# Attention logits made head by head, segment softmax with two long scans and one carry

## The edit

The exponent of the decay is made by ACT in the first turn of the loop. The penalties at the borders of nodes (`pen`, now bfloat16) are made by DVE ahead of the first unit, from destinations that ACT's queue loads in the block before the loop. The logits are made head by head, with the distance scaled on ACT, in an order in which PE reads its 128 columns without a staging copy. Turned units are evicted by ACT, with four PSUM tiles in turn. There is one scan each way; both carries go through PE in one step and are applied with two masks, made by ACT from a second load of the destinations, in four pieces. The exponential is taken in the eviction of the units turned back.

Lines removed are mostly left out; they stand in the kernel above.

```diff
--- before.py
+++ after.py
 BIG = 1e30
+FAR = 2.0 ** 100
...
@@ -1935,7 +1936,7 @@
-def edges_relational(net, kvm, q3_parts, m_parts, met, v_rows):
+def edges_relational(net, kvm, q3_parts, m_parts, met, v_rows, dec, dec_rows, dst, pen, ends, weight):
...
+        small = n.sb("small", [P, 6, H])
+        edge_dst = n.sb("edge_dst", [P, 2])
+        apart = n.sb("apart", [P, 3])
...
         with nc.Block() as block:
...
+                eng.memset(edge_dst[:, :], -1.0).then_inc(edged, 1)
...
+            @block.scalar
+            def _(eng):
+                for c in range(CH):
+                    eng.dma_start(dst[c * H:(c + 1) * H, :], bc(chunks[c:c + 1, :], [H, CE])).then_inc(dst_in, 16)
+                eng.wait_ge(edged, 1)
+                for c in range(1, CH):
+                    eng.dma_start(edge_dst[c * H:(c + 1) * H, 0:1], bc(chunks[c - 1:c, last:CE], [H, 1])).then_inc(dst_in, 16)
+                for c in range(CH - 1):
+                    eng.dma_start(edge_dst[c * H:(c + 1) * H, 1:2], bc(chunks[c + 1:c + 2, 0:1], [H, 1])).then_inc(dst_in, 16)
+                eng.dma_start(dec[:, :, :].rearrange("p t h -> p (t h)"), dec_rows).then_inc(dec_in, 16)
+                eng.wait_ge(small_in, 48)
+                eng.activation(small[:, 3, :], small[:, 1, :], ACT.Exp, scale=-1.0).then_inc(small_exp, 1)
...
+                for c, name in enumerate(("decay_scale", "logit_alpha", "hyp_beta")):
+                    eng.dma_start(small[:, c, :], everywhere(dram["L3_gnn_" + name], H)).then_inc(small_in, 16)
...
                 split(eng, steps, rel[:, :], cut2[:, 0, :], cut2[:, 1, :], cut2[:, 2, :])
+                eng.wait_ge(small_exp, 1)
+                steps = Steps(eng, small_done)
+                steps.done(eng.tensor_scalar(small[:, 3, :], small[:, 3, :], 1.0, None, ALU.add))
+                steps.settle()
+                steps.done(eng.reciprocal(small[:, 4, :], small[:, 3, :]))
+                steps.settle()
+                steps.done(eng.tensor_scalar(small[:, 5, :], small[:, 4, :], 1.0, None, ALU.subtract))
+                steps.done(eng.tensor_scalar(weight[:, 0, :], small[:, 4, :], 1.0 / DH ** 0.5, None, ALU.mult))
+                steps.settle()
+                eng.tensor_tensor(weight[:, 1, :], small[:, 5, :], small[:, 2, :], ALU.mult)
         with nc.Block() as block:
...
                 for b in range(3):
                     build_turned(net, eng, 0, b, places, places_in, pt, pt_in, q_in)
+                steps = Steps(eng, penned)
+                eng.wait_ge(dst_in, 16 * (3 * CH - 2))
+                steps.done(eng.tensor_tensor(pen[:, 1:CE], dst[:, 1:CE], dst[:, 0:last], ALU.not_equal))
+                steps.done(eng.tensor_tensor(apart[:, 2:3], dst[:, 0:1], dst[:, last:CE], ALU.not_equal))
...
+                steps.settle()
+                steps.done(eng.tensor_scalar(pen[:, 1:CE], pen[:, 1:CE], -BIG, None, ALU.mult))
+                steps.done(eng.tensor_scalar(apart[:, :], apart[:, :], -BIG, None, ALU.mult))
+                steps.settle()
+                steps.done(eng.tensor_copy(pen[:, 0:1], apart[:, 0:1]))
...
+                steps.done(eng.tensor_scalar(ends[:, 4:5], dst[:, 0:1], FAR, None, ALU.mult))
+                steps.done(eng.tensor_scalar(ends[:, 5:6], dst[:, last:CE], -FAR, None, ALU.mult))
+                steps.done(eng.tensor_scalar(ends[:, 2:4], apart[:, 0:2], apart[:, 2:3], None, ALU.add))
+                steps.settle()
                 for i, final in rolling(eng, last_turn(net, eng)):
                     units = look_up_units(net, eng, i)
...
@@ -2070,6 +2121,13 @@
                         eng.activation(mk, mk, ACT.Square).then_inc(squared[s], 1)
                         eng.dma_start(v_rows[bass.ds(units[b] * UNIT, UNIT), :].rearrange("(p k) d -> p k d", k=K4),
                                       ks[:, s, :, D:2 * D]).then_inc(v_out[s], 16)
+                        if isinstance(i, int) and b == 4:
+                            eng.wait_ge(dec_in, 16)
+                            eng.activation(dec[:, :, :], dec[:, :, :], ACT.Tanh).then_inc(bent, 1)
+                        if isinstance(i, int) and b >= 6:
+                            eng.wait_ge(bent, 1)
+                            for h in range((b - 6) * H // 2, (b - 5) * H // 2):
+                                eng.activation(dec[:, :, h:h + 1], dec[:, :, h:h + 1], ACT.Exp, scale=small[:, 0, h:h + 1]).then_inc(decayed, 1)
...
-def logits(net, met, dot, dec, dec_rows):
...
+def logits(net, met, dot, weight, dst, dst_in):
...
+        dist = n.sb("dist", [P, NU * K4])
+        far = n.sb("far", [P, H // 2, NU * K4])
+        act, used = n.sem("act"), n.sem("used")
+        chunks = net.dst_rows.rearrange("(c e) -> c e", c=CH)
+        by_chunk = dot[:, :, :].rearrange("p t h -> p (t h)").rearrange("p (x c h) -> p x c h", c=CH, h=H)
         with nc.Block() as block:
+            @block.scalar
+            def _(eng):
+                eng.activation(dist[:, :], met[:, :, H:H + 1].rearrange("p t o -> p (t o)"), ACT.Sqrt).then_inc(act, 1)
+                eng.wait_ge(act, 1)
+                for h in range(H):
+                    if h >= H // 2:
+                        eng.wait_ge(used, h - H // 2 + 1)
+                    eng.activation(far[:, h % (H // 2), :], dist[:, :], ACT.Copy, scale=weight[:, 1, h:h + 1]).then_inc(act, 1)
+            @block.vector
+            def _(eng):
+                for h in range(H):
+                    eng.wait_ge(act, h + 2)
+                    eng.scalar_tensor_tensor(out=by_chunk[:, :, :, h], in0=met[:, :, h].rearrange("p (c x) -> p x c", c=CH), scalar=weight[:, 0, h:h + 1],
+                                             in1=far[:, h % (H // 2), :].rearrange("p (c x) -> p x c", c=CH), op0=ALU.mult, op1=ALU.add).then_inc(used, 1)
             @block.sync
             def _(eng):
...
+                for c in range(CH):
+                    eng.dma_start(dst[c * H:(c + 1) * H, :], bc(chunks[c:c + 1, :], [H, CE])).then_inc(dst_in, 16)
+def segment_softmax(net, dot, dec, lt, run, pen, ends, masks, dst, dst_in):
+    nc = net.nc
     n = net.scope("sm_")
     last = CE - 1
+    PIECES = [(0, 4), (4, 7), (7, 10), (10, CU)]
+    TR = 4
+    piece_of = [p for p, (lo, hi) in enumerate(PIECES) for _ in range(lo, hi)]
     with n:
...
+        pair = n.sb("pair", [P, 4])
+        rows = n.sb("rows", [1, 4, P])
+        states = n.sb("states", [1, 2, P])
+        carried = n.sb("carried", [1, 2, P])
+        reach = n.sb("reach", [P, 2])
+        turned = [n.ps(f"turned{t}", [P, K4, P]) for t in range(TR)]
+        flat, spread = n.ps("flat", [1, 4, P]), n.ps("spread", [P, 2])
+        decayed, turned_s, placed = (n.sem(s) for s in ("decayed", "turned_s", "placed"))
         view = dot[:, :, :].rearrange("p (c j k) h -> p c j k h", c=CH, k=K4)
...
+        by_chunk = dot[:, :, :].rearrange("p t h -> p (t h)").rearrange("p (x c h) -> p x c h", c=CH, h=H)
+        rows_of_chunks = dot[:, :, :].rearrange("p t h -> p (t h)").rearrange("p (x q) -> p x q", q=P)
+        dec_by_chunk = dec[:, :, :].rearrange("p (c x) h -> p x c h", c=CH)
         with nc.Block() as block:
             @block.vector
             def _(eng):
...
+                for lo, hi in PIECES:
+                    part = slice(lo * K4, hi * K4)
+                    eng.tensor_tensor(by_chunk[:, part], by_chunk[:, part], dec_by_chunk[:, part], ALU.mult).then_inc(decayed, 1)
+            @block.tensor
+            def _(eng):
+                for j in range(CU):
+                    eng.wait_ge(decayed, piece_of[j] + 1)
+                    if j >= TR:
+                        eng.wait_ge(placed, j - TR + 1)
+                    for k in range(K4):
+                        mm = eng.transpose(turned[j % TR][:, k, :], rows_of_chunks[:, j * K4 + k, :], net.ident[:, :])
+                    mm.then_inc(turned_s, 1)
+            @block.scalar
+            def _(eng):
+                for j in range(CU):
+                    eng.wait_ge(turned_s, j + 1)
+                    eng.activation(lt[:, j * UNIT:(j + 1) * UNIT].rearrange("p (q k) -> p k q", k=K4), turned[j % TR][:, :, :], ACT.Copy).then_inc(placed, 1)
+        dve, flat_in, spread_in, subtracted, turned_b = (n.sem(s) for s in ("dve", "flat_in", "spread_in", "subtracted", "turned_b"))
+        evicted, masked = n.sem("evicted"), n.sem("masked")
+        best = run
         with nc.Block() as block:
             @block.vector
             def _(eng):
-                steps = Steps(eng, dve2)
-                steps.done(eng.tensor_tensor_scan(run[:, :], pen[:, 0:CE], lt[:, :], start[:, 0:1], ALU.add, ALU.max))
+                steps = Steps(eng, dve)
+                steps.done(eng.tensor_tensor_scan(run, pen[:, 0:CE], lt, -BIG, ALU.add, ALU.max))
+                steps.done(eng.tensor_copy(pair[:, 0:1], ends[:, 2:3]))
+                steps.done(eng.tensor_copy(pair[:, 2:3], ends[:, 3:4]))
+                steps.done(eng.memset(carried[:, :, :], -BIG))
```

(185 more changed lines are left out.)

8 lines of the change are left out of this document (removed).

## The computation

```python
euclid = jnp.sum(q_dst * k_src, axis=-1) / np.float32(np.sqrt(DH))
...
decay_raw = jnp.tanh(jax.nn.relu(dec_in @ Wd1 + bd1) @ Wd2 + bd2)
decay = jnp.exp(decay_scale[None, :] * decay_raw)
euclid = euclid * decay
...
man_dist = jnp.linalg.norm(m[src] - m[dst], axis=-1)[:, None]
hyp = -hyp_beta[None, :] * man_dist * decay
alpha = jax.nn.sigmoid(logit_alpha)[None, :]
logits = alpha * euclid + (1.0 - alpha) * hyp
seg_max = jax.ops.segment_max(logits, dst, num_segments=n)
ex = jnp.exp(logits - seg_max[dst])
denom = jax.ops.segment_sum(ex, dst, num_segments=n)
attn = ex / denom[dst]
agg = jax.ops.segment_sum(v_src * attn[..., None], dst, num_segments=n).reshape(n, D)
```

## Baseline

| what | number |
|---|---|
| profiled execution, its time / its span | 7639.0 us / 7637.3 us |
| busy PE, DVE, ACT, POOL | 4148.9, 4480.4, 665.2, 4511.5 us |
| gather of the loop, `l_ks<-kvm` (POOL, x832) | 788.0 us busy, 947 ns each |
| an element-wise DVE pass over 128x6656 (`d_dot`, `sm_pen`, `sm_lt`) | 7.09 us |
| an ACT pass over 128x6656 (`e_dec`, `sm_lt`) | 5.75 us |
| DVE eviction of a turned unit, 128x512 (`sm_lt<-sm_turned`) | 1.06 us, with 1.41 us idle before it |
| turning back, from the first copy to the last | 6804.64 to 6845.8 us |
| load of `e_dec`, 3.4 MB on the SP queue | 11.6 us to landing, 285 GB/s |
| load of `sm_best`, 3.4 MB in 16 broadcasts | 64 GB/s |

### Profiler output for the unedited kernel

One profiled execution on the slowest core, in us unless ns is written; L12 is line 12 of the kernel. 1 busy time (PEld: TensorE's weight loads), 2 busy tenths in 40 slices (PEclk: granted clock), 3 DMA queues, 4 the chain that ended last, 5 costly groups with the idle time before them and its releaser, 6 DMA issues. The chain is left out here.

```text
span 7637.3 us, 117495 instructions
## 1 busy us (share of the span) xinstructions
PE 4148.9 (54%) x26407; PEld 3388.2 (44%) x26407; DVE 4480.4 (59%) x13238; ACT 665.2 (9%) x1645; POOL 4511.5 (59%) x4790
## 2 busy tenths in 40 slices
PE   1457777712222235555536666766366666219965
PEld 0256666612222235545434555552255555207744
DVE  7733333353323335555557777775687787559967
ACT  0011111100000000000001000002111111101112
POOL 0067777747777766776735777760277777205622
PEclk9955555555555557777868888886688888659977
DMA  2032222235555545555525555550499999504410
GB/s 61 18 113 52 53 52 53 55 102 149 148 150 150 148 129 155 161 154 156 161 69 166 149 149 148 147 130 5 147 292 291 291 292 291 127 8 125 124 45 13
DMA packets 954096, 998.71 MB, mean 131 GB/s; under 512 B 402155, under 2 KB 715700, under 8 KB 953580
## 3 DMA queue, kind: packets, MB, share of 16 engines
q1 hardware_dynamic: 663683, 490.72, 24.5%
q0 software_dynamic: 173296, 438.96, 19.4%
q10 hardware_dynamic: 117024, 68.06, 2.9%
HBM read 816.09 MB, written 181.12 MB: 131 GB/s over the span
## 5 line engine op out<-in xcount | busy, mean ns | idle before, releaser
L1156 DVE TENSOR_SCALAR l_hot<-iota,rel 128x128 f32<-128x128 f32 x3328 | 778.0, 302 | 874.2 <-PE l_sums L1341 674.3
L1126 POOL DMA_INDIRECT l_xs<-x,l_idx x832 | 809.2, 973 | 351.6 <-issue 225.3
L1126 POOL DMA_INDIRECT l_msg<-hs,l_idx x832 | 845.6, 1016 | 289.3 <-issue 211.8
L1126 POOL DMA_INDIRECT l_kvs<-kv,l_idx x832 | 806.3, 969 | 283.3 <-issue 222.4
L801 POOL DMA_INDIRECT sorted_rows<-l_rows,l_to_i x832 | 807.4, 970 | 267.4 <-issue 220.5
L1126 POOL DMA_INDIRECT l_ks<-kvm,l_idx x832 | 788.0, 947 | 268.3 <-issue 207.4
L851 PE MATMUL l_q<-l_slab,l_pt 128*128 128x128 bf16 x2496 | 303.7, 311 | 772.4 <-DVE l_pt L747 769.0
L997 PE MATMUL l_backs<-l_low,l_back 128*128 128x128 f32 x2080 | 395.3, 348 | 570.2 <-DVE l_low L962 570.2
L2088 PE MATMUL l_q<-l_slab,l_pt 128*128 128x256 bf16 x2496 | 421.5, 312 | 374.6 <-DVE e_met L2050 373.1
L851 PEld LDWEIGHTS l_q<-l_slab,l_pt 128*128 128x128 bf16 x2496 | 249.0, 144 | 827.2 <-DVE l_pt L747 538.5
L997 PEld LDWEIGHTS l_backs<-l_low,l_back 128*128 128x128 f32 x2080 | 336.1, 246 | 626.8 <-DVE l_low L962 626.8
(11 more groups left out here) (400 smaller groups left out, 8553.3 us busy)
## 6 DMA issues: line engine op xcount, KB each, us to landing
l_ea<-in_ea SPq DMA_DIRECT2D x416, 256.0 KB, 2.8
l_places<-rel_rows SPq DMA_DIRECT2D x624, 128.0 KB, 3.5
l_back<-sorted_rows SPq DMA_DIRECT2D x260, 264.0 KB, 3.3
v_rows<-l_ks ACTq DMA_DIRECT2D x208, 256.0 KB
l_v<-v_rows SPq DMA_DIRECT2D x208, 256.0 KB
l_slab<-q_parts SPq DMA_DIRECT2D x416, 96.0 KB
l_slab<-x_parts SPq DMA_DIRECT2D x208, 96.0 KB, 3.4
l_slab<-m_parts SPq DMA_DIRECT2D x208, 96.0 KB
```

The source lines that it names most:

```text
L1126: return eng.indirect_dma_start(out=out, out_offset=None, in_=table, in_offset=bass.IndirectOffsetOnAxis(ap=idx, axis=0))
L1156: made = eng.tensor_scalar(hot[:, slot(b), k, :], net.iota[:, :], place, None, ALU.is_equal)
```

## Timing with the edit

Faster: a run takes 1.5% less time than it did.

The kernel after takes 7521.09 us (median, 7517.2 to 7528.6); the kernel before took 7640.93 us beside it. The ratio is 0.9845, with a 95% interval of 0.9826 to 0.9864. The profiled execution after has a span of 7521.4 us, before 7637.3 us.

The account below looks back on a forecast made before the run. It saw the 284 us stretch from logits to clearing, where little else runs, as lying on the path: 183 us off, less 48 us lost at the loop's start, net about 135 us; 7497 us, range 7468 to 7535.

Parts of the forecast that it names:

- The gain, forecast at 183 us: Stretch from the start of the logits to the clearing of the accumulators, 284 us before: 180 to 185 us come off.
- the new stretch at 95 to 105 us: Logits to clearing after the change, summed from logits, decay and turning, scans, carry, masked passes and block ends.
- the logits: First part of the stretch: square root, then eight heads of 832 elements at the 7.1 us rate, about 14 us.
- scans and carry: Softmax part of the stretch: two scans 28 us and the carry 5, with the masks ready nearly level with the scans.
- turning: Decay and turning in the stretch, with evictions on ACT: about 18 us.
- the rest: End of the stretch: three passes in four pieces 22 us, the last units and block ends 8.
- The loss ahead of the loop, forecast at 45 us: Loop start: first unit released at about 5567, only four slots filled ahead by gathers, so some 45 us lost.
- 66 us: Destination load moved ahead of the loop: again about 66 us, to 5550, its queue blocking the issuer, here ACT.
- 13 us of penalties: DVE's making of the penalties after the destination load and before the first unit, about 13 us.
- Tanh and the exponentials in the first turn, forecast at 3 us: Work added to the loop's first turn, claimed to cost perhaps 3 us more.

## Looking back

### Why the prediction was near, and where it missed

The forecast was 7497 us, with a range of 7468 to 7535; the kernel takes 7521.09 us.

**The gain, forecast at 183 us, is 184.9 us.** This is the main cause of the outcome: the chain of whole-tile work between the loop and the weighted sums, from the start of the logits to the clearing of the accumulators, shrank from 284.1 to 99.2 us. The traces split it by stage, from one start to the next; these lines of the kernel before stand at the edges:

```profile
6576.26 5.75 ACT L2130 ACTIVATE e_dec<-e_dec 128x6656 f32<-128x6656 f32 x1 [20.93 <-DMA e_dec<-dec_rows]
...
6590.02 7.08 DVE L2150 TENSOR_TENSOR d_dot<-e_met,lg_small 128x6656 f32<-128x6656 f32 x1
...
6730.49 14.08 DVE L2270 TENSOR_TENSOR_SCAN sm_run<-sm_pen,sm_start,sm_lt 128x6656 f32<-128x6656 f32 x1 [11.44 <-PEq L2242]
...
6791.35 7.09 DVE L2286 TENSOR_TENSOR sm_lt<-sm_lt,sm_best 128x6656 f32<-128x6656 f32 x1
```

- Logits fell from 57.0 to 19.6 us. The first 26.8 us before, up to 6590.02, went to the decay's load, its tanh and its scaling, which the change moved ahead of the loop and into it.
- Turning, with the wait for the destinations, fell from 66.5 to 16.0 us; the penalties at the borders of nodes, 11.1 us, left the stretch.
- Scans and carries fell from 93.5 to 36.0 us: four scans of 14.0 us and two trips through DRAM, 18.6 us each from scan to scan, became two scans, a carry of 4.4 us through PE and 3.0 us of waiting for the masks.
- The rest up to the clearing fell from 56.0 to 27.6 us.

Part of the gain is not arithmetic: with only the destination load of the old kernel issued earlier, its stretch fell to 255.1 us, so 29 of the 185 us were a wait for that load. The other parts are read from the two traces; no run has them one by one.

The forecast put the new stretch at 95 to 105 us, which leaves 179 to 189 us to come off, not quite the 180 to 185 it wrote. That 183 came out so close is in part luck, as single terms missed both ways: the logits took 19.6 us for 14, because the eight passes, one for each head, over strided elements were put at the contiguous rate, 7.1 us, and took 14.8 (a pass of the same kind over contiguous 128x2048 took 2.35 us, which is 0.95 us for the 832 elements of a head, by an estimate, against 1.85); scans and carry took 36.0 for 33; turning took 2 us less than forecast, and the rest 27.6 for 30.

**The loss ahead of the loop, forecast at 45 us, is 63 us** (64.9 us until DVE's first unit, less 1.7 us by which the loop is shorter). This is the step that failed. The change loads the destinations ahead of the loop, and DVE makes the penalties from them before its first unit. The forecast had the block of loads before the loop end a little later, with ACT's blocked issue, then gathers fill four slots while DVE alone waits for the destinations until 66 us after their issue. In the trace the whole block waits, and DVE then goes to the penalties with no idle time ahead of them. The block lasts 69.8 us instead of 17.2 and ends 31 us after ACT has issued its loads, because small loads and copies on another queue are slow while the large loads run: the median from issue to landing of six copies of 0.2 KB at its end is 27.2 us, where the kernel before has 1.7. So the gathers start late too, and the first unit comes 64.9 us later. Three runs bear on this:

- Having DVE make the penalties after the loop instead moved the first unit 11.3 us forward, made the loop 11.8 us longer and left that block at 69.0 us: DVE's wait was not the cause.
- Leaving the destination load out brought that block down to 24.1 us and took 48.6 us off the time from its start to the clearing, so that load is the main part.
- The penalties are 11 us, and a few more belong to the decay's load: issued behind that block, it took 4.9 us off.

How the large load holds up the small transfers is not settled. With two chunks of destinations in one issue, which kept only about two of 16 DMA engines busy, the six copies took 2.2 us, but the small loads ahead of them still released DVE 26 us after the last was issued. The forecast's own times for this part do not quite add up either: 5550 and 13 us of penalties make 5563, not the 5567 it wrote.

**Why that load is slow** was not asked in the forecast, which took 66 us as given. It moves 3.4 MB at 64 GB/s. With as much as two engines busy instead of nine it still moved 56 GB/s, and with other source rows 62. Writing rows that lie eight partitions apart, in place of eight neighbours per issue, gave 217 GB/s and brought the ratio to 0.9793. So the rate hung on the place of the rows that one issue writes; that run also has 16 rows in an issue and all engines busy, which, by an estimate at the 7 GB/s that each busy engine carried, would give some 115 GB/s. The Trainium skill (SBUF — State Buffer, Door 1: The DMA port swizzle) says that four neighbouring partitions share one of 16 ports of 27.2 GB/s each. Eight neighbours then reach two ports, 54 GB/s by an estimate from that page, and rows eight apart reach eight, 218 GB/s. The measured 217 agrees with the second; the measured 64 lies above the first, and no run shows where the difference comes from.

**Tanh and the exponentials in the first turn, forecast at 3 us, cost nothing measurable.** From the first unit to the logits pass 1041.0 us, before 1042.7.

Of the 24 us between forecast and result, 15 are the loss ahead of the loop (63 for 48, with the 3 us of the first turn), less 2 that the gain was larger. Most of the rest lies outside the two stretches: the kernel before took 7640.93 us beside the new one, 7.5 us more than the 7633.43 on which the forecast stood.

### What to carry to other kernels

A load moved out of the critical stretch isn't free where it lands: look at what small transfers run beside it there, and whether a block ends with them. Read the GB/s and the DMA busy share of a load before moving it. Here the load reached 64 GB/s where another of the same size reached 285, and another order of its rows was worth 37 us. When long whole-tile passes stand in a chain, sum them from the trace: here that sum held to 2 us, with misses of up to 6 us in single terms that partly cancelled.
